# Counted tries in a threshold search, normalising on GpSimd, and fused last rows of an attention

### What is the reference?

```python
def _L0_attn_a_ref(x, w_qkv, w_fc, b_fc, gamma, beta):
    ...
    att = jax.nn.softmax(jnp.einsum('bqd,bkd->bqk', q, k) * scaling, axis=-1)
    y = jnp.einsum('bqk,bvd->bqd', att, v)
    y = jnp.einsum('bqd,ed->bqe', y, w_fc) + b_fc
    h = x + y
    mu = jnp.mean(h, axis=-1, keepdims=True)
    var = jnp.var(h, axis=-1, keepdims=True)
    return (h - mu) * jax.lax.rsqrt(var + LN_EPS) * gamma + beta

def _L0_ffn_ref(x, gate_w, w1, w2):
    k = int(EXPERT_CAP * t / NUM_EXPERTS)
    scores = jnp.einsum('ntd,de->nte', x, gate_w)
    probs = jnp.transpose(jax.nn.softmax(scores, axis=-1), (0, 2, 1))
    g, m = jax.lax.top_k(probs, k)
    ...

x = L0_attn_a_x
x = x + _L0_attn_a_ref(_layernorm(x), ...)
x = x + _L0_ffn_ref(_layernorm(x), ...)
x = x + _L0_attn_b_ref(_layernorm(x), ...)
x = x + _L0_ffn_ref(_layernorm(x), ...)
```

### Which lines change?

Three edits:

1. In the linear rounds the candidate points carry the current point as their first element. A round counts how many of its three tries are reached by enough keys (`passed`) and adds that many strides to all four candidates of the next round, which were moved to the next step size beforehand (`onward`). The table of steps holds four numbers per round, the first of them zero. The rounds stay 15.
2. GpSimd, not ScalarE, normalises the fourth sequence in `ffn_route`, ahead of the zeros that it wrote first before. Each sequence has its own semaphore.
3. The last rows of the first attention are closed by operations with two steps on 128 columns each, with the reciprocal deviation as the last factor, and GpSimd adds beta to the old rows beforehand.

```diff
-                add_rows(B - 1)
-                dve.wait_ge(s_first, ONE + B)
+                last = B - 1
+                dve.wait_ge(s_exp, ONE + B * T)
+                done.step(nc.vector.reciprocal(rinv[:], rowsum[:, last % 2]))
+                settle()
+                done.step(nc.vector.tensor_tensor(wsum[:], rinv[:], rowsum[:, last % 2], ALU.mult))
+                settle()
+                dve.wait_ge(s_crow, ONE + B)
                 dve.wait_ge(s_xb, ONE + B)
-                nc.vector.tensor_tensor(h[:], h[:], xb[(B - 1) % 2][:], ALU.add).then_inc(s_h, 1)
-                rows_var(B - 1)
-                norm_rows(B - 1)
-
+                for t in range(T):
+                    after = nc.vector.scalar_tensor_tensor(h[:, t, :], crow[last % 2][:], wsum[:, t:t + 1], xb[last % 2][:, t, :],
+                                                           ALU.mult, ALU.add)
+                after.then_inc(s_h, 1)
+                rows_var(last)
+                need(dve, s_new, last)
+                for t in range(T):
+                    nc.vector.scalar_tensor_tensor(hn[:, t, :], h[:, t, :], hmean[:, t:t + 1], w["gamma"][:],
+                                                   ALU.subtract, ALU.mult).then_inc(s_hn, 1)
+                dve.wait_ge(s_hstd, hstd.expect())
+                done.step(nc.vector.reciprocal(hrstd[:], hwork[:, 2, :]))
+                settle()
                 dve.wait_ge(s_hn, ONE + B * T)
-                rows = net.x[:, (B - 1) * T:, :]
-                done.step(nc.vector.tensor_tensor(hn[:], hn[:], w["gamma"][:, None, :].to_broadcast([P, T, P]), ALU.mult))
-                settle()
-                done.step(nc.vector.tensor_tensor(hn[:], hn[:], w["beta"][:, None, :].to_broadcast([P, T, P]), ALU.add))
-                settle()
-                done.step(nc.vector.tensor_tensor(rows, rows, hn[:], ALU.add))
+                dve.wait_ge(s_xbeta, ONE + 1)
+                for t in range(T):
+                    row = net.x[:, last * T + t, :]
+                    done.step(nc.vector.scalar_tensor_tensor(row, hn[:, t, :], hrstd[:, t:t + 1], row, ALU.mult, ALU.add))
                 settle()
                 tile_stats(net, B - 1, range(T))
...
                     weights_low(3 * b + 2)
+                pool.wait_ge(s_xs, ONE + B * T)
+                rows = net.x[:, (B - 1) * T:, :]
+                nc.gpsimd.tensor_tensor(rows, rows, w["beta"][:, None, :].to_broadcast([P, T, P]), ALU.add).then_inc(s_xbeta, 1)
...
             @block.gpsimd
             def _(pool):
 
+                need(pool, s_shift, 1)
+                for t in range((B - 1) * T, NT):
+                    nc.gpsimd.tensor_scalar(xs[:, t, :], net.x[:, t, :], mean[:, t:t + 1], rstd[:, t:t + 1],
+                                            op0=ALU.subtract, op1=ALU.mult).then_inc(s_xs[B - 1], 1)
                 nc.gpsimd.memset(zeros[:], 0.0).then_inc(s_zeros, 1)
...
                 norm_x(1)
                 xT_high(0)
                 xT_high(1)
-                norm_x(3)
                 xT_high(2)
                 xT_high(3)
...
-                for n in range(SCALES, rounds):
-                    probe(n, unit[:], reach)
+                linear = steps[:, 1 + TRIES * SCALES:STEPS].rearrange("p (n k) -> p n k", n=LINEAR)
+                done.step(nc.vector.tensor_scalar(stride[:], linear[:, :, 1], unit[:], None, op0=ALU.mult))
+                done.step(nc.vector.tensor_scalar(seek[0][:], linear[:, 0, :], unit[:], reach, op0=ALU.mult, op1=ALU.add))
+                settle()
+                for n in range(LINEAR):
+                    now = seek[n % 2]
+                    for i in range(TRIES):
+                        nc.vector.tensor_scalar(reached[:, i, :], key[:], now[:, 1 + i:2 + i], 0.0, op0=ALU.is_ge, op1=ALU.add,
+                                                accum_out=cnt[:, i:i + 1]).then_inc(s_cnt, 1)
+                    if n + 1 < LINEAR:
+                        done.step(nc.vector.tensor_scalar(onward[:], linear[:, n + 1, :], unit[:], now[:, 0:1], op0=ALU.mult, op1=ALU.add))
+                    need(dve, s_count, SCALES + n + 1)
+                    done.step(nc.vector.tensor_scalar(found[:, 1:1 + TRIES], psC[:, 0:TRIES], float(CAP), 0.0, op0=ALU.is_ge, op1=ALU.add,
+                                                      accum_out=passed[:]))
+                    settle()
+                    if n + 1 < LINEAR:
+                        done.step(nc.vector.scalar_tensor_tensor(seek[(n + 1) % 2][:], stride[:, n:n + 1].to_broadcast([P, 1 + TRIES]),
+                                                                 passed[:], onward[:], ALU.mult, ALU.add))
+                    else:
+                        done.step(nc.vector.scalar_tensor_tensor(reach, stride[:, n:n + 1], passed[:], now[:, 0:1], ALU.mult, ALU.add))
+                    settle()
...
-    steps += [(i + 1) / 8 * 4.0 ** -n for n in range(11) for i in range(3)]
+    steps += [i / 8 * 4.0 ** -n for n in range(LINEAR) for i in range(4)]
```

More of the change, by code:

```diff
@@ L24 @@
 ROW = P + E
-STEPS = 1 + 3 * 15
+LINEAR = 11
+STEPS = 13 + 4 * LINEAR
 SCALE = float(P) ** -0.5
@@ L137, in load_stage @@
     net.early, net.plain = early, plain
-    net.steps_of = STEPS - 1
 def norm_var(nc, dve, done, sem_var, stats, work, mean):
@@ L216, in attention_a @@
         s_scale, s_shifted, s_new = sem("hn_gamma"), sem("hn_beta"), sem("x_new")
+        s_xbeta = sem("x_beta")
         def need(eng, s, n):
@@ L589, in ffn_route @@
         base, twice, unit = sb("base", [P, 1]), sb("twice", [P, 1]), sb("unit", [P, 1])
+        seek = [sb(f"seek{i}", [P, 1 + TRIES]) for i in range(2)]
+        onward, stride, passed = sb("onward", [P, 1 + TRIES]), sb("stride", [P, LINEAR]), sb("passed", [P, 1])
         reached, cnt = sb("reached", [P, 1 + TRIES, SPAN], F16), sb("cnt", [P, 1 + TRIES], F16)
@@ L601, in ffn_route @@
         s_var, s_std, s_dve, s_shift = sem("var"), sem("std"), sem("dve"), sem("shift")
-        s_xs = [sem(f"xs{i}") for i in range(2)]
+        s_xs = [sem(f"xs{b}") for b in range(B)]
         s_xT, s_xhi, s_xlo, s_lg, s_gate = sem("xT"), sem("x_hi"), sem("x_lo"), sem("logits"), sem("gate")
@@ L609, in ffn_route @@
         xn_tiles = xn_dram.rearrange("(t p) c -> p t c", p=P)
-        rounds = net.steps_of // TRIES
+        rounds = SCALES + LINEAR
         def by_tile(ap, b):
@@ L621, in xs_done @@
         def xs_done(eng, b):
-            need(eng, s_xs[b % 2], (b // 2 + 1) * T)
+            need(eng, s_xs[b], T)
         net.raise_sems()
@@ L718, in norm_x @@
                         nc.scalar.activation(xs[:, i, :], net.x[:, i, :], ACT.Identity, bias=shift[:, i:i + 1],
-                                             scale=rstd[:, i:i + 1]).then_inc(s_xs[b % 2], 1)
+                                             scale=rstd[:, i:i + 1]).then_inc(s_xs[b], 1)
                 def xT_high(b):
@@ L751, in norm_x @@
                         nc.vector.tensor_scalar(xs[:, i, :], net.x[:, i, :], mean[:, i:i + 1], rstd[:, i:i + 1],
-                                                op0=ALU.subtract, op1=ALU.mult).then_inc(s_xs[b % 2], 1)
+                                                op0=ALU.subtract, op1=ALU.mult).then_inc(s_xs[b], 1)
                 def xT_low(b):
```

### What did one profiled run look like?

The page is one execution under the profiler, slowest core; times in us unless marked ns, Lnnn a source line. Parts: engine busy times, 40 slices in busy tenths (PEclk is TensorE's granted clock), DMA queues, the critical chain, the costliest instruction groups (busy, mean ns, idle before and its releaser), DMA issues. The chain is left out here.

```text
span 1243.1 us, 26958 instructions
## 1 busy us (share of the span) xinstructions
PE 902.9 (73%) x10246; PEld 701.4 (56%) x10246; DVE 954.1 (77%) x2066; ACT 663.8 (53%) x1225; POOL 833.6 (67%) x448
## 2 busy tenths in 40 slices
PE   3665230199996488999899999999899850149998
PEld 1222030089885256666666766666666740038997
DVE  5488768668776467888988888888978958847786
ACT  2686350043332377777777877777777741024433
POOL 0266230177761699999999999999999303058773
PEclk9789555599998799999999999999999955569999
DMA  9000030045541269999999999999999932025553
GB/s 314 6 0 1 0 118 22 14 84 91 91 88 22 51 121 171 179 166 175 171 179 183 175 171 174 172 175 172 168 175 178 163 85 72 0 60 94 110 109 83
DMA packets 377630, 142.51 MB, mean 115 GB/s; under 512 B 330272, under 2 KB 368160, under 8 KB 377248
## 3 DMA queue, kind: packets, MB, share of 16 engines
q1 hardware_dynamic: 368800, 129.79, 56.6%
q0 software_dynamic: 8704, 11.02, 5.6%
HBM read 23.03 MB, written 12.85 MB: 29 GB/s over the span
## 5 line engine op out<-in xcount | busy, mean ns | idle before, releaser
L961 POOL DMA_INDIRECT xg<-xn,idx x128 | 146.7, 1146 | 158.8 <-issue 91.4
L1325 PE MATMUL psO<-v_hi,pT_hi 128*128 128x128 f16 x1152 | 202.9, 221 | 17.3 <-DMA pT_lo<-p_lo 15.4
L1333 DVE TENSOR_REDUCE nmax<-psS 128x1 f32<-128x1024 f32 (+7 forms) x256 | 182.3, 748 | 31.2 <-PE psS L1276 31.2
L1325 PE MATMUL psO<-v_hi,pT_lo 128*128 128x128 f16 x1152 | 202.9, 220 | 0.0
L1325 PE MATMUL psO<-v_lo,pT_hi 128*128 128x128 f16 x1152 | 202.8, 220 | 0.0
L1378 ACT ACTIVATE psS<-psS,nmax 128x1024 f32<-128x1024 f32 (+7 forms) x256 | 184.3, 724 | 13.3 <-DVE nmax L1333 13.3
L1341 DVE TENSOR_TENSOR p_lo<-psS,p_hi 128x1024 f16<-128x1024 f32 x144 | 173.2, 1203 | 0.0
L1274 PE MATMUL psS<-qk_hi,qk_hi 128*128 128x512 f16 (+3 forms) x384 | 126.2, 329 | 35.0 <-POOL qk_lo L1552 26.0
L1386 ACT ACTIVATE p_hi<-psS 128x1024 f16<-128x1024 f32 x144 | 147.2, 1022 | 5.3 <-DMA pT_lo<-p_lo 4.9
L1543 POOL TENSOR_TENSOR turned<-straight,cos 128x1024 f32<-128x1024 f32 x48 | 112.9, 2352 | 32.8 <-ACT straight L1395 32.8
L1325 PEld LDWEIGHTS psO<-v_hi,pT_hi 128*128 128x128 f16 x1152 | 113.4, 98 | 32.5 <-DMA pT_lo<-p_lo 21.8
(11 more groups left out here) (229 smaller groups left out, 2711.7 us busy)
## 6 DMA issues: line engine op xcount, KB each, us to landing
swapped<-straight SPq DMA_DIRECT2D x96, 256.0 KB, 4.1
xn<-rows SPq DMA_DIRECT2D x8, 544.0 KB, 3.4
w_raw<-in_w SPq DMA_DIRECT2D x2, 2048.0 KB, 10.4
sums<-zeros SPq DMA_DIRECT2D x8, 512.0 KB, 5.1
sums<-sums SPq DMA_DIRECT2D x8, 512.0 KB, 4.2
pT_lo<-p_lo SPq DMA_TRANSPOSE x144, 3.5
x<-in_x SPq DMA_DIRECT2D x4, 512.0 KB, 5.2
xg<-xn,idx POOLq DMA_INDIRECT x128
```

Source lines behind the costliest of these rows:

```text
L961: pool.indirect_dma_start(xg[n % XB][:, c, :], None, xn_dram, bass.IndirectOffsetOnAxis(ap=idx[:, c, n:n + 1], axis=0)).then_inc(s_xg[n % ...
L1325: last = pe.matmul(psO[:, z * P:(z + 1) * P], p[:, at + i, :], v[r][:, i, cols], start=(i == 0 and m == 0), stop=(i == q and m == 2))
L1333: last = nc.vector.reduce_max(nmax[:, u, z:z + 1], bank_of(u)[:, columns(at, q)], AX_X, negate=True)
```

### How long did it take before?

| | |
|---|---|
| time, median of 3 runs | 1247.36 us (1245.07 to 1247.54) |
| the profiled execution's own time | 1245.09 us |
| its span | 1243.1 us |
| PE busy | 902.9 us (73%) |
| DVE busy | 954.1 us (77%) |
| ACT busy | 663.8 us (53%) |
| POOL busy | 833.6 us (67%) |

### What happened to the run time?

About level: a run takes 0.44% less time than it did.

The changed kernel takes 1242.61 us (median of 20 runs, 1232.61 to 1246.59); the kernel before, timed beside it, 1246.92 us (20 runs, 1240.94 to 1254.59). The ratio is 0.9956, 95% interval 0.9938 to 0.9973: 5.5 us less, between 3.4 and 7.7 (the two medians by themselves differ by 4.3). The profiled execution took 1239.32 us with a span of 1237.5 us, against a span of 1243.1 before.

What follows compares the result with a forecast made beforehand. The prediction took the five engines' single-file hand-overs, with VectorE's chain, as the bound. Attention rows -2.3 us once and -2.6 us for each of two routings gave -7.5 us: 1240.0 us, between 1235.5 and 1244.8.

Steps and rivals of the forecast that it cites:

- The tries operation goes, its successor hides in the idle 0.28 us: Linear search rounds: dropping the tries operation saves 0.33 us with hand-over; its replacement fits the idle time before the counts.
- Counting costs a comparison and an accumulator read: Linear search rounds: counting passed tries costs about 0.16 plus 0.085 us; net about -0.22 a round, -2.2 us for each routing.
- The first attention's last rows save 2.3 us: End of first attention: three sets of eight operations save 1.9 us, overlap with ScalarE's root about 0.4; -2.3 us, once.
- That saving reaches the end: First attention's last rows: what leaves VectorE's chain should leave the kernel's end too, here 2.3 us.
- Moving the fourth normalising to GpSimd saves 0.4 us in each routing, at 0.4 to 0.7 us an operation: Normalising before each routing: GpSimd's eight operations end long before TensorE's fourth turn, which ScalarE held back by 0.37 us.
- The sum, 7.5 us: Whole kernel: both routings -5.2 us, with the attention rows -7.5 us; faster by over 0.2% given 0.87.
- GpSimd's work might slow VectorE and eat the gain: Normalising: GpSimd slows VectorE beside it, part of the strongest way to no gain or a loss, ending at about 1248 us.

### Why was the prediction right, and where its steps missed?

The main cause of the gain is the shorter chain of VectorE operations in the threshold search. The linear round fell from 2.28 to 2.03 us because the operation that made its tries (0.32 with the hand-over) was replaced by one that fits into the wait for TensorE's counts (the addition behind it costs 0.07 more than the old maximum); the eleven rounds fell from 25.31 to 23.02 us in each of the two routings, 4.6 us in all. That this reaches the end was shown with four times as many rounds of either form: 1395.11 us with the old rounds against 1376.03 with the new, a difference of 19 to 21 us and never under 17.0 between any two times, where 88 rounds at 0.25 less the new set-up are 21.

Step by step:

- *The tries operation goes, its successor hides in the idle 0.28 us.* Right: from the start of a round to its counts it is 1.57 us in both kernels.
- *Counting costs a comparison and an accumulator read.* The read of 0.085 us added nothing (0.20 us from the counts to the next operation, before and after); the addition that replaced the maximum cost 0.07 more instead. 2.2 us for each routing were forecast, 2.29 were measured.
- *The first attention's last rows save 2.3 us.* VectorE's stretch there fell by 1.93 (13.74 to 11.81). Of the missing 0.37, 0.34 lies in one operation: the product of reciprocal and row sums, with two operands in SBUF, took 0.51 us instead of 0.17 while GpSimd's beta addition ran, and ended 0.03 us behind it; the rest of the chain was as forecast. All six kernels with that addition show 0.51, the two without it 0.17. The forecast moved the addition to GpSimd as if it cost VectorE nothing. The Trainium skill's page GPSIMD Engine Reference, section Specifications, states that GpSimd shares its SBUF interfaces with VectorE and contends with instructions that have two SBUF inputs. This trace agrees, with 0.51 against 0.17, while the reciprocal before it, with one input, took 0.18 in both.
- *That saving reaches the end.* Only in part, a miss: the engines' meeting behind it took 3.09 us instead of 2.64. With the old closing operations put back and the two other edits kept it was 2.73, so 0.36 belongs to the new ones, and the edit is worth 1.6 us, not 2.3. The 0.36 passes between VectorE's release from the meeting and its first operation (0.47 us instead of 0.11); its cause is open.
- *Moving the fourth normalising to GpSimd saves 0.4 us in each routing, at 0.4 to 0.7 us an operation.* An operation took 0.85 us, beyond the range given, but the eight still ended (163.5 us in the first routing) before TensorE came to the fourth sequence (166.2). Where TensorE's granted clock was 0.50 throughout, the stretch from the first normalising to the logits' first use took 14.96 instead of 15.34 us, the 0.4 forecast. Not forecast was that it is often shorter: 13.13 us in the second routing, where TensorE had 6.8 us at 2.4 GHz. With the normalising put back on ScalarE both routings took 15.34 us, although TensorE was at the upper clock for 3.4 us of one of them; with GpSimd, at the upper clock for as long and at nearly the same place, one stretch took 13.94.
- *The sum, 7.5 us.* The touched stretches lost 9.0 us in the two traces, of which 1.8 in the second routing came with the clock; without them it is 7.2. That this is so close to the sum is partly luck: the attention rows brought 0.8 less than forecast, the search 0.2 more, and some 0.3 came from side effects that were not forecast (0.2 in each routing's statistics and 0.37 in the first routing's lists, less 0.4 in the second meeting, where SyncE had more semaphores to raise and clear). The measured gain is 5.5 us (3.4 to 7.7 by the interval). The rest isn't a cost of the change that could be shown: the stages that it doesn't touch took 764 to 773 us and 148 to 151 us in eight profiled kernels (before, changed and six variants), in no order of their routings' lengths. With 22 linear rounds instead of 11 the time was 1.0284 of before (1.0259 to 1.0309), where the touched stretches alone give 1.030. A give-back of the order of 1 us can't be ruled out by these runs; a third of the saving can, by the pair with 44 rounds.
- *GpSimd's work might slow VectorE and eat the gain.* It took place in small, besides the product above: VectorE's sixteen normalising operations in the second routing beside GpSimd's took 4.48 us instead of 4.26 (2.20 and 2.28 against 2.13 each), far from the gain.

### What carries over to other kernels?

In a loop whose steps wait for each other, look for the operation that needs nothing of this round's answer and move it into the wait for that answer; one dependent operation less is worth its length and its hand-over, every round. A saving of some microseconds below the scatter of the untouched stages is read from marks in the trace and made visible by multiplying the rounds of both forms, not by putting it back once: here the kernel with the old search back took 1242.52 us, no more than the changed kernel's 1242.61, while its two searches were 4.6 us longer together.

### What did the runs show of the hardware?

- The granted clock of TensorE in the normalising stretch was 0.50 throughout in three of four stretches where ScalarE normalises the fourth sequence, and mixed in eleven of twelve where GpSimd does; there it rose 5.1 to 11.8 us after the first normalising, for 3.4 or 6.8 us, during or behind the transposes of the first two sequences. Why it rose more often with GpSimd is not shown. The Trainium skill's page TensorE: Matmul & The Clock Gate, Part 1: The HAM clock gate, has the clock at one of two levels, 1.2 or 2.4 GHz, with the moment of the change different from run to run. The rows here agree: 0.50 and 1.00 where a stretch has one level, and a rise at different moments.
- Between two stages SyncE raises one semaphore after another, mostly 0.058 us apart in the trace; the changed kernel raises 29 instead of 27 ahead of each routing. Ahead of the second one it also clears four ranges, 0.07 us each. The second meeting took 2.51 us before and 2.90 or 2.91 in the changed kernel and its six variants.
- GpSimd normalises 128 columns of 128 rows with a mean and a factor for each row in 0.85 us, where VectorE takes 0.27 and ScalarE 0.40 (2.13 and 3.17 us for eight).
- While GpSimd wrote zeros (155.75 to 156.70 us in the kernel before), VectorE's operation for the mean, 128x32 with one input, took 0.44 us instead of the 0.18 it takes with GpSimd idle. With the zeros written later, the operations from the routing's first one to the first normalising took 1.90 instead of 2.10 us.
